# Four attention layers in one kernel: value products of the last layer between row pairs, first-layer sums on added chunks, the bias fold at another place, and products on zeros in two gaps

## What was changed

- Last layer: the step that normalises a pair's values gets the tick right behind its value products, one earlier than before, and so the next pair's first value half can take an earlier tick too.
- Layers s, x and 2: the turned scores come one tick later behind the shift.
- First layer: VectorE adds the four chunks of probabilities, and one product with the matrix of means takes the place of four. The value products of the second sequence come behind the first sequence's query and key products.
- The fold of biases (12 products of one column, L830) runs in the glue of the first layer, ahead of the second sequence's residual, in place of the glue of layer s.
- The two rows of the query tiles that the shift fills are cleared beside the load of the keys, once for all four groups, and not behind each half of the queries.
- TensorE runs 12 bf16 products of 512 columns on zeros before the first loads have landed, and 12 more ahead of the first row of layer s.

```diff
+        LAST_KEYS.append(keys.tick)
...
         VSREADY[b] = at(Step("ACT", "v_s_copy", after=[value], b=b), keys.tick + 3)
+        if b == 0:
+            FOLDED.append(chain(b, VSREADY[b].tick, [VSREADY[b]], [Step("PE", "fold"), Step("DVE", "fold_add")])[0])
...
-        end = [VSREADY[b]]
+        end = [VSREADY[b]] + FOLDED
     elif layer == "s":
-        if b == 0:
-            first = chain(b, tick, first, [Step("PE", "fold"), Step("DVE", "fold_add")])
...
-SHIFT_LAG = {"0": 2, "s": 3, "x": 2, "2": 2}
+SHIFT_LAG = {"0": 2, "s": 4, "x": 3, "2": 3}
...
         turn = at(Step("ACT", "recip_turned", i, after=[val] + back, b=s.b), 0)
         norm3 = at(Step("DVE", "normalise3", i, after=[turn], b=s.b), 0)
+        norm3.tick = turn.tick = val.tick + 1
         VALUES3[i] = (rec, val, norm3)
...
             _t = _v.items[-1].tick + (2 if _s.layer == "0" or _g == SG - 1 and _v is _vs[-1] else PV_LAG[_s.layer])
+            if (_s.layer, _s.b) == ("0", 1):
+                _t = LAST_KEYS[0] + 1
             while _t in PV_AT:
...
+        nothing = biased[:, :, :].rearrange("p t q -> p (t q)")
...
-        MOVED_BY = {("s", 0): 64, ("x", 0): 160, ("2", 0): 256, ("s", 1): 0, ("x", 1): 96, ("2", 1): 192}
+        MOVED_BY = {("s", 0): 64, ("x", 0): 128, ("2", 0): 192, ("s", 1): 0, ("x", 1): 64, ("2", 1): 128}
...
                     sp.wait_ge(turn_full, SLOT["s" if layer == "x" else "x", b].groups[-1].t_items[-1].m + 1)
+                    for hp in range(2):
+                        nothing = k_tiles[66:68, 0, 0, :, :].bitcast(F32).rearrange("p g n -> p (g n)")
+                        sp.dma_start(q_tiles[shift_rows(hp), b, hp, :, :, :].bitcast(F32).rearrange("p g j q -> p (g j q)"),
+                                     nothing).then_inc(q_cleared[b], 16)
                     for i in range(4):
...
                                      queries[rows, gs, :]).then_inc(q_moved[b][r], 16)
-                    for hp in range(2):
-                        nothing = k_tiles[66:68, 0, 0, 0:2, :].bitcast(F32).rearrange("p g n -> p (g n)")
-                        sp.dma_start(q_tiles[shift_rows(hp), b, hp, gs, :, :].bitcast(F32).rearrange("p g j q -> p (g j q)"),
-                                     nothing).then_inc(q_moved[b][r], 16)
...
+            def keep_warm(n, to):
+
+                for i in range(n):
+                    pe.matmul(to, nothing[:, 0:P], nothing[:, :], start=True, stop=True)
...
                     if s.layer == "s":
+                        if s.b == g.g == 0:
+                            keep_warm(12, to)
                         pe.wait_ge(k_moved[s.b], 32)
                     elif g.g == 0:
                         pe.wait_ge(k_back[s.b], 128 if s.layer == "x" else 256)
+                        pe.wait_ge(q_cleared[s.b], 32 if s.layer == "x" else 64)
                     half = 0 if s.layer == "s" else g.g // 2
                     pe.wait_ge(q_moved[s.b][half], MOVED_BY[s.layer, half])
...
                     for c in range(4):
                         pe.matmul(o[:, 0:SQ], vals0[:, s.b * 4 + c, :], p[:, c // 2, c % 2, :], start=(c == 0), stop=(c == 3))
-                    for c in range(4):
-                        mm = pe.matmul(o[:, SQ:2 * SQ], w("mean"), p[:, c // 2, c % 2, :], start=(c == 0), stop=(c == 3))
+                    pe.wait_ge(chunks_added, s.b + 1)
+                    mm = pe.matmul(o[:, SQ:2 * SQ], w("mean"), sums[:, SQ:2 * SQ], start=True, stop=True)
...
+            pe.wait_ge(zeros_made, 1)
+            keep_warm(12, ps_o[:, 0, :])
             pe.wait_ge(loaded, 16 * N_FIRST)
...
+            def add_chunks(v):
+
+                dve.wait_ge(turn_free, v.items[-1].m + 1)
+                if v.group.slot.b:
+                    dve.wait_ge(pv_full, v.v)
+                p = probs[:, v.items[0].e % RING, :, :, :].rearrange("p c i q -> p q (c i)")
+                dve.tensor_reduce(sums[:, SQ:2 * SQ], p, AX.X, ALU.add).then_inc(chunks_added, 1)
...
                     copy(TURN_AT[t])
+                if t in PV_AT and PV_AT[t].group.slot.layer == "0":
+                    add_chunks(PV_AT[t])
...
+            pool.memset(nothing[:, :], 0.0).then_inc(zeros_made, 1)
             pool.memset(maxima[:, :, :], 0.0)
```

More of the change, by code:

```diff
@@ L252, in glue @@
     return end
-VSREADY, KSREADY, SPLIT_K, FC0 = {}, {}, {}, {}
+VSREADY, KSREADY, SPLIT_K, FC0, LAST_KEYS, FOLDED = {}, {}, {}, {}, [], []
 MOVE_TICKS, K_OUT_TICKS = 4, 2
-SHIFT_LAG = {"0": 2, "s": 3, "x": 2, "2": 2}
+SHIFT_LAG = {"0": 2, "s": 4, "x": 3, "2": 3}
 PV_LAG = {"s": 4, "x": 3, "2": 3}
@@ L562, in program @@
         k_out = {k: sem("keys_out_" + k) for k in "x2"}
+        q_cleared = [sem(f"shift_rows_cleared_{b}") for b in range(B)]
         k_back = [sem(f"keys_back_{b}") for b in range(B)]
+        zeros_made = sem("zeros_made")
         k_moved = [sem(f"keys_moved_{b}") for b in range(B)]
         q_lo_s = sem("low_parts_of_queries")
+        chunks_added = sem("chunks_added")
         done = {"PE": sem("steps_by_tensor"), "ACT": sem("steps_by_scalar"), "DVE": sem("steps_by_vector"),
```

## The program it belongs to

```python
# layer 0
attn = jax.nn.softmax(jnp.einsum('bqf,bkf->bqk', qp, kp), axis=-1)
return jnp.einsum('bqk,bkf->bqf', attn, vp) + q
...
# layer 1
sa = _merge_heads(_sdpa(q, k, v, bias)) @ self_out_w.T + self_out_b
x = _layernorm(x + sa, ln1_g, ln1_b)
...
ca = _merge_heads(_sdpa(q, kx, vx)) @ cross_out_w.T + cross_out_b
x = _layernorm(x + ca, ln2_g, ln2_b)
h = x @ w12.T + b12
a, b_ = jnp.split(h, 2, axis=-1)
ff = jax.nn.silu(a) * b_ @ w3.T + b3
x = _layernorm(x + ff, ln3_g, ln3_b)
...
# layer 2
x = q_x + out @ Wo.T + bo
h = jax.nn.silu(x @ W1.T + b1)
x = x + h @ W2.T + b2
```

## The kernel as it stood

| | |
|---|---|
| median of 3 runs | 490.3 us (490.25 to 494.22) |
| profiled execution | 489.17 us |
| its span | 487.4 us |
| mean granted TensorE clock | 0.962 |
| TensorE busy | 411.0 us (84%) |
| VectorE busy | 267.9 us (55%) |
| ScalarE busy | 257.3 us (53%) |
| GpSimd busy | 37.0 us (8%) |
| chain that ended last | TensorE 65%, VectorE 11%, ScalarE 11%, issue 6%, DMA 3%, sync queue 3% |

### Profiler output for the unedited kernel

The page is one execution under the profiler, slowest core; times in us unless marked ns, Lnnn a source line. Parts: engine busy times, 40 slices in busy tenths (PEclk is TensorE's granted clock), DMA queues, the critical chain, the costliest instruction groups (busy, mean ns, idle before and its releaser), DMA issues.

```text
span 487.4 us, 6613 instructions
## 1 busy us (share of the span) xinstructions
PE 411.0 (84%) x2298; PEld 241.8 (50%) x2298; DVE 267.9 (55%) x668; ACT 257.3 (53%) x444; POOL 37.0 (8%) x27
## 2 busy tenths in 40 slices
PE   4887578989789889997799978988798998998885
PEld 1556445666445446544355535644354554554452
DVE  5304534455587686611597439765455466556651
ACT  2214326545356666765366745559467446456641
POOL 9921102200000000000000000000000000000000
PEclk9989869988899999999899989999999999999998
DMA  9501430060160150005100010000000000000000
GB/s 347 222 0 42 111 107 1 4 165 6 47 86 2 46 78 11 1 1 86 46 1 0 1 46 1 1 1 0 1 1 1 2 0 1 0 2 11 1 1 11
DMA packets 8928, 18.23 MB, mean 37 GB/s; under 512 B 1568, under 2 KB 6688, under 8 KB 8256
## 3 DMA queue, kind: packets, MB, share of 16 engines
q1 hardware_dynamic: 8896, 17.81, 14.0%
HBM read 11.12 MB, written 2.36 MB: 28 GB/s over the span
## 4 chain that ended last, share of the span: by engine, by line
PE 65%; DVE 11%; ACT 11%; issue 6%; DMA 3%; SPq 3%; DVEq 0%; ACTq 0%
PE ps_o L804 7%; PE ps_r L686 7%; PE ps_o L876 6%; PE ps_r L689 6%; PE ps_t L723 6%; PE ps_t L859 4%; DVE row_max L913 3%; ACT probs L1078 3%; PE ps_t L772 3%; PE ps_t L777 2%; PE ps_g L837 2%; ACT q_tiles L1092 2%; PE ps_g L845 2%; PE ps_g L848 2%; PE ps_g L841 2%
## 5 line engine op out<-in xcount | busy, mean ns | idle before, releaser
L913 DVE TENSOR_REDUCE row_max<-ps_r 128x1 f32<-128x512 f32 x132 | 87.8, 686 | 35.8 <-PE ps_r L689 30.0
L689 PE MATMUL ps_r<-k_tiles,q_tiles 128*128 128x512 f32 (+1 forms) x192 | 84.3, 468 | 18.7 <-DVE row_max L917 7.5
L1078 ACT ACTIVATE probs<-ps_t 128x1024 f32<-128x1024 f32 x66 | 67.1, 1022 | 46.3 <-PE ps_t L723 37.8
L689 PEld LDWEIGHTS ps_r<-k_tiles,q_tiles 128*128 128x128 f32 x192 | 37.8, 201 | 52.0 <-DVE row_max L913 19.8
L1178 ACT ACTIVATE probs<-biased,neg_max 128x512 f32<-128x512 f32 x64 | 46.3, 723 | 31.3 <-DVE neg_max L927 31.2
L927 DVE CUSTOM_DVE_ANT_0 biased<-ps_r,neg_mask 128x512 f32<-128x512 f32 x64 | 43.3, 688 | 30.6 <-PE ps_r L686 30.2
L723 PE MATMUL ps_t<-q_tiles,k_tiles 128*128 128x512 f32 x160 | 57.3, 440 | 2.9 <-ACT q_tiles L1092 2.7
L917 DVE CUSTOM_DVE_ANT_0 biased<-ps_r,dist_b 128x256 bf16<-128x256 f32 x64 | 25.5, 422 | 24.6 <-PE ps_r L689 23.6
L1092 ACT ACTIVATE q_tiles<-ps_t 2x512 fp32r<-2x512 f32 x48 | 28.2, 588 | 18.4 <-PE ps_t L700 17.8
L723 PEld LDWEIGHTS ps_t<-q_tiles,k_tiles 128*128 128x128 f32 x160 | 30.0, 195 | 14.8 <-ACT q_tiles L1092 4.5
L859 PE MATMUL ps_t<-w_sb,probs 128*128 128x128 f32 x256 | 34.5, 278 | 2.2 <-ACT probs L1178 2.2
(11 more groups left out here) (147 smaller groups left out, 596.5 us busy)
## 6 DMA issues: line engine op xcount, KB each, us to landing
w_sb<-rest_w SPq DMA_DIRECT2D x1, 4224.0 KB, 15.7
k_tiles<-k_dram_x SPq DMA_DIRECT2D x16, 128.0 KB, 5.2
q_tiles<-hidden SPq DMA_DIRECT2D x32, 64.0 KB
k_tiles<-k_dram SPq DMA_DIRECT2D x16, 128.0 KB, 5.0
q_tiles<-hidden SPq DMA_DIRECT2D x8, 128.0 KB
k_tiles<-ctx_n SPq DMA_DIRECT2D x4, 256.0 KB, 4.5
w_sb<-early_w SPq DMA_DIRECT2D x1, 832.0 KB, 5.7
ctx_sb<-ctx_t SPq DMA_DIRECT2D x1, 512.0 KB, 4.1
```

The costliest lines, as they stand in the source:

```text
L689: pe.matmul(to[:, 0:s.keys], q_tiles[:, s.b, r.hp, g.g, r.j, q], k_tiles[:, s.b, r.hp, g.g, 0:s.keys], start=True, stop=True).then_inc(row ...
L913: dve.tensor_reduce(to, src[:, 0:SK], AX.X, ALU.max, negate=True).then_inc(row_free, 1)
L1078: ins = act.activation(to.rearrange("p c j q -> p (c j q)"), flat, ACT.Exp)
```

## Expected

TensorE was taken to bound the kernel, busy 411.0 of 487.4 us. The terms -8 - 3.7 - 2 - 2.6 - 3 - 1 + 5 gave -15.3, so 475 us, range 467 to 482.

## Timing with the edit

Faster: a run takes 4.0% less time than it did.

The changed kernel takes 472.7 us (median of four runs, 471.7 to 473.6) where the kernel before takes 492.3 us (490.3 to 495.2): a ratio of 0.960, 95% interval 0.953 to 0.966. The profiled executions are 489.17 and 472.86 us, with spans of 487.4 and 470.8 us, 16.6 us apart. The medians are further apart because the kernel before spreads by about 6 us from run to run with its mean granted clock: its runs of 489 to 490 us have 0.966, those of 494 to 495 us 0.949 to 0.956, and the one profiled (489.17 us, 0.962) was of the first kind. Medians and ratios leave out three slower executions under a lower granted clock: one of 499.1 us of the kernel before, one of 484.7 us with the fold put back and one of 481.6 us with the turned scores a tick earlier again.

What follows compares the result with a forecast made beforehand.

Steps and rivals of the forecast that it cites:

- The slow case: Whole kernel: fold and zeros cost 10 us, turned scores stretch six layer ends by 1 us, last-layer wait remains; about 496 us.
- The last layer, minus 8: Last layer: earlier normalisation leaves transposes and one value half in each gap, removing waits before row maxima; minus 8 us.
- the feared turn into a wait for exponentials: Last layer, within the slower outcome of about 496 us: its wait only becomes one for exponentials.
- The cleared rows, minus 3: Moves of queries: clearing rows with the keys takes two DMAs out of each; of 4.9 us of waits, about minus 3.
- The fold, minus 3.7 at its old place and plus 3.7 at its new one: Fold leaves the middle of the chain, minus 3.7 us; the second sequence's queries wait for it around 50 us, plus 3.7.
- The zeros ahead of layer s, plus 2.6: Before layer s: 12 products on zeros run whether the keys are there or not, 0.22 us each; plus 2.6 us.
- The later turned scores, minus 1: Turned scores placed later behind the shift: minus 1 us.
- The start and the first-layer sums, minus 2 and minus 2.6: Start: warm products shorten the first passes, minus 2 us; first layer: one product replaces each sequence's sums, 2.6 us in all.
- products that move forward: First stage: moved value products bring the first sequence's queries forward, second's keys later; with fold and zeros, plus 5 in all.

## Afterwards

### Why the prediction held, and where its terms were off

The forecast was 475 us, from 467 to 482; the kernel took 472.7 us, against 492.3 before. Its largest term, the last layer, held in size and in cause; several others were off, some in one direction and some in the other, and their errors nearly cancelled. That the total came within 3 us is therefore in part luck. (The slow case that the forecast put at 496 us adds up to 495.)

**The main causes of the measured gain** are three: the order of the work in the last layer, 8.0 us by the trace when made alone (ratio 0.983, interval 0.976 to 0.990); the clearing of two tile rows no longer behind the moved queries, 9.4 us by the medians (482.1 against 472.7 us when put back) and 8.3 us by the trace, 0.8 of which it was behind before the first of these moves; and the move of the fold of biases (twelve products of one column) out of layer s, 3.9 us by the trace and 4.0 us by the medians when put back (476.8 us), a difference that is not clear of noise, as the intervals of the two ratios overlap. By the traces they add up to 20.2 us. The whole gave 19.5 us by the medians (492.3 to 472.7) and 16.6 us by the two traces; the parts were taken one at a time, one added to the kernel before and two taken out of the changed one, and how much of the excess is noise, how much the cost of the other parts, stays open. The later turned scores and the zeros ahead of layer s gave nothing that the medians show.

**The last layer, minus 8: right, in size and in cause.** The forecast said that VectorE's 0.42 us normalisation stood between two row maxima, that one gap between row pairs held too little TensorE work, and that transposes with one value half in each gap would cover VectorE's two rows. The period of a pair of heads went from 7.34 to 6.56 us, the waits ahead of the rows from 11.9 to 4.7 us, and the feared turn into a wait for exponentials was small: 3.0 us against 2.2 with this part alone. The forecast's sum took 0.70 us from each of the last eight pairs; the period fell by 0.78.

**The cleared rows, minus 3: right in kind, too small by a factor of two to three.** The step that failed took the waits for these DMAs, 4.9 us in total, as the most that could be won. With the clearings put back, TensorE waited 6.9 us for these DMAs instead of 2.4 for the moves alone, and behind two of the waits the clock was down as well: around a wait of 2.40 us the granted clock was 0.50, TensorE's lower level of 1.2 GHz, from 125 to 131 us, where around the changed kernel's wait of 1.16 us it was 1.00. The length of a wait alone does not tell: with the zeros ahead of layer s left out, a wait of 1.15 us at the same place came with 0.66 from 120 to 125 us, and with the clearings put back a wait of 1.64 us left the clock at 1.00. A wait has to be priced with what TensorE may do slowly behind it. The Trainium skill, TensorE: Matmul & The Clock Gate, "What's actually happening", says that the gate follows how busy TensorE has been and knows two levels only. The rows agree on the levels, as whole stretches stand at 0.50 or at 1.00; on the other point the fold below shows that an engine that the profile has as busy can still lose its clock. The two clearings took 1.33 us of issues, and the second landed 1.86 us after its issue began, with 8 KB. The Trainium skill, DMA: Bandwidth & Descriptors, "Latency and other measured facts", puts a DMA's fixed cost at about 2 us and the larger part of it on HBM; the 1.86 us here, for a move within SBUF, are close to that.

**The fold, minus 3.7 at its old place and plus 3.7 at its new one: the first term should have been 7.2.** The forecast priced twelve single-column products at their length. In layer s they also took the clock down: with the fold put back there it was 0.83 during the products and 0.50 to 0.53 in the six microseconds behind, with TensorE busy for 8.85 of these 9 us. With 17 products of 512 columns in their place, as long and after the same waits, it stayed at 1.00. The gain there was therefore 7.2 us. That kernel, which leaves out the fold, was no faster in all (493.8 us, ratio 1.000): its clock fell later at another place, so the 7.2 us are a local price. At the new place the fold took 4.73 us, and the clock was 0.66 from 45 to 50 us and 0.50 from 50 to 55 us, where it was 1.00 in both with the fold put back; so eight passes of the next query products took 3.75 us, where the next eight, at the full clock again, took 1.89. Putting it back made the stage 5.2 us earlier, of which 3.2 us reached layer s's first normalisation. The net was about 4 us where the two terms gave 0.

**The zeros ahead of layer s, plus 2.6: right where they stand, wrong for the end.** Eleven recorded products took 3.14 us, and without them the next steps came 2.8 us earlier; but the clock then fell to 0.66 at 120 us, where it is 1.00 with them, and 0.7 us were left at the end, none in the medians (472.8 against 472.7 us).

**The later turned scores, minus 1: nothing.** With them one tick earlier again the kernel took 471.0 us (470.2 to 474.1), no clear difference from 472.7. Waits for the shift were 5.2 us instead of 1.3, but waits for row maxima and for moves were shorter by about as much.

**The start and the first-layer sums, minus 2 and minus 2.6: seen locally, not priced at the end.** The first six passes took 1.13 + 1.88 us where they had taken 2.08 + 2.90, so the zeros at the start made these passes about 2 us shorter. (The load they wait for landed 1.2 us later in this trace, at 7.37 us against 6.17; in two other kernels without these zeros it landed at 7.4 as well.) The first sequence's first-layer normalisation came 3.6 us earlier. That the sum over chunks costs VectorE 1.92 us, between two query steps of the next stage, was in no term. None of this reached layer s: the second sequence's query products began at 51.66 us in both kernels, held by the fold, and layer s's first normalisation was 1.9 us later than before. With the fold put back in layer s it was 1.4 us earlier than before (102.16 against 103.55 us), so it was the fold and the zeros ahead of layer s that used up what the start had won. The forecast also took 1.3 us off these two costs (3.7 and 2.6 us counted as 5) for products that move forward, with no row behind the size. The start, the sums and the order of the value products were not run alone, so their own share of the result stays open.

### What to carry to other kernels

When a chain of TensorE work has gaps, count what lies between two uses of the same bank: a gap that holds less work than its reader needs waits every time, and moving one piece from the full gap to the empty one pays at every repetition. Price a wait of TensorE, or a run of single-column products, with the slower clock that may stand behind it, not with its own length alone: here the local price of the fold was 7.2 us in place of 3.7, and the clearings cost 8.3 us where 4.5 us of waits were added. And a local gain of 2 to 3 us in the middle of such a kernel can vanish by the end, so judge it by runs and not by the steps right behind it.

### What was not expected of the hardware

- Single-column products lowered TensorE's clock while the engine counted as busy: after 12 of them (24 recorded passes) in 3.41 to 3.71 us the granted clock was 0.50; 17 products of 512 columns in 3.84 us at the same place left it at 1.00.
- The clock can fall at one wait and not at another of the same length: waits of 1.15 and 1.16 us at the same move of queries, in two kernels that differ only in products on zeros far ahead, came with 0.66 and 1.00 in the same 5 us.
- A VectorE sum of 1,024 values per partition, read with a stride of one chunk of 256 values, took 1.92 us, 1.9 ns for each value, where the row maxima of 512 adjacent values take 0.686 us, 1.3 ns each. Whether it is the stride was not tried.
- The same kernel, the one before, ran in 489 us with a mean granted clock of 0.966 and in 495 us with 0.956, on one chip; the changed kernel's four runs stayed within 2 us.
